# The order of scores, row passes, seeds and bites in the four-half schedule of an attention stage

**Profiler page.** One profiled execution on the slowest core, in us unless ns is written; L12 is line 12 of the kernel. 1 busy time (PEld: TensorE's weight loads), 2 busy tenths in 40 slices (PEclk: granted clock), 3 DMA queues, 4 the chain that ended last, 5 costly groups with the idle time before them and its releaser, 6 DMA issues.

```text
span 1822.0 us, 29397 instructions
## 1 busy us (share of the span) xinstructions
PE 1747.6 (96%) x10380; PEld 1064.2 (58%) x10380; DVE 1209.0 (66%) x2155; ACT 1319.8 (72%) x1608; POOL 1339.0 (73%) x711
## 2 busy tenths in 40 slices
PE   7999999999999999999999999999999998999998
PEld 4555555555665455556655555556655554598887
DVE  5666666666676657766766667667666578765565
ACT  3777777776678777776677877776687867665775
POOL 2788888888677868898668778897668677642664
PEclk9999999999999999999999999999999999999999
DMA  4411111113322011133212111132222111633441
GB/s 133 154 47 42 47 42 47 41 56 102 123 82 67 26 36 47 47 105 128 76 57 66 42 47 41 56 105 62 70 69 66 33 50 59 188 117 124 147 140 36
DMA packets 142932, 137.72 MB, mean 76 GB/s; under 512 B 60740, under 2 KB 121284, under 8 KB 141764
## 3 DMA queue, kind: packets, MB, share of 16 engines
q1 hardware_dynamic: 139716, 127.38, 23.2%
q0 software_dynamic: 3072, 8.46, 1.3%
HBM read 102.70 MB, written 29.69 MB: 73 GB/s over the span
## 4 chain that ended last, share of the span: by engine, by line
PE 69%; POOL 9%; DVE 6%; issue 6%; ACT 6%; DMA 2%; SPq 1%; POOLq 0%; DVEq 0%; ACTq 0%
PE av_ps L1200 19%; PE score_ps L1184 14%; PE spare_ps L1160 8%; PE spare_ps L1144 7%; POOL prob_sum L1058 6%; PE spare_ps L441 4%; PE spare_ps L1137 4%; PE y_ps L1782 4%; PE h_ps L1753 3%; DVE max_of L1361 3%; PE spare_ps L1211 3%; ACT probs L1295 2%; DMA x<-x 1%; ACT score_ps L1303 1%; PE spare_ps L490 1%
## 5 line engine op out<-in xcount | busy, mean ns | idle before, releaser
L1058 POOL TENSOR_TENSOR prob_sum<-prob_sum,probs 128x1024 f32<-128x1024 f32 (+1 forms) x384 | 908.2, 2365 | 156.4 <-ACT probs L1295 122.8
L1361 DVE TENSOR_REDUCE max_of<-spare_ps 128x1 f32<-128x512 f32 x1024 | 656.2, 682 | 277.7 <-PE spare_ps L1160 271.6
L1295 ACT ACTIVATE probs<-score_ps 128x1024 f32<-128x1024 f32 x512 | 504.3, 1022 | 294.0 <-PE score_ps L1184 287.9
L1303 ACT ACTIVATE score_ps<-shift_all 128x1024 f32<-128x1024 f32 x510 | 509.8, 1028 | 1.0
L1200 PE MATMUL av_ps<-probs,v 128*64 128x512 f32 x2048 | 495.3, 604 | 0.5 <-ACT probs L1295 0.5
L1160 PE MATMUL spare_ps<-k_hi,q_hi 64*128 64x512 f32 x1024 | 236.5, 455 | 36.9 <-DVE max_of L1361 31.4
L1200 PEld LDWEIGHTS av_ps<-probs,v 128*64 128x64 f32 x2048 | 127.0, 136 | 232.1 <-issue 193.6
L1160 PEld LDWEIGHTS spare_ps<-k_hi,q_hi 64*128 64x128 f32 x1024 | 99.2, 184 | 256.9 <-issue 206.2
L1054 POOL TENSOR_TENSOR prob_sum<-probs 128x1024 f32<-128x1024 f32 (+1 forms) x64 | 150.4, 2350 | 128.1 <-ACT probs L1295 128.0
L1184 PE MATMUL score_ps<-q_hi,k_hi 64*128 64x512 f32 x1024 | 215.1, 413 | 7.7 <-ACT score_ps L1303 7.3
L1184 PE MATMUL score_ps<-q_hi,k_lo 64*128 64x512 f32 x1024 | 203.5, 390 | 0.0
(11 more groups left out here) (279 smaller groups left out, 2299.4 us busy)
## 6 DMA issues: line engine op xcount, KB each, us to landing
shift_all<-shifts SPq DMA_DIRECT2D x64, 512.0 KB, 3.9
o_transposed<-sums SPq DMA_DIRECT2D x64, 256.0 KB, 3.0
v<-in_L_ffn_W_dram SPq DMA_DIRECT2D x16, 1024.0 KB, 5.8
o_in<-o_transposed SPq DMA_DIRECT2D x28, 512.0 KB, 4.2
w_raw<-in_L_attn_Wq_dram SPq DMA_DIRECT2D x64, 64.0 KB, 2.4
w_raw<-in_L_attn_Wk_dram SPq DMA_DIRECT2D x64, 64.0 KB, 2.2
wv_raw<-in_L_attn_Wv_dram SPq DMA_DIRECT2D x32, 128.0 KB, 3.3
shifts<-neg_rows SPq DMA_DIRECT2D x256, 1.0 KB
```

The costliest lines, as they stand in the source:

```text
L1058: pool.tensor_tensor(out, out, probs[:, n % RING, heads], ALU.add).then_inc(prob_added, 1)
L1295: act.activation(probs[:, n % RING], score_ps[n % 2][:, :, :], ACT.Exp).then_inc(probs_ready, 1)
L1303: act.activation(score_ps[n % 2][:, :, :], shift_all[:, u % 2], ACT.Copy).then_inc(seeded, 1)
L1361: dve.tensor_reduce(max_of[:, u % 2, kh, j, hd:hd + 1], bank[:, :], AX.X, ALU.max).then_inc(pass_read, 1)
```

**Timings so far.**

| what | value |
|---|---|
| median of 3 runs | 1822.86 us |
| profiled execution, its own time | 1823.77 us |
| span of its profile | 1822.0 us |
| TensorE (PE) busy | 1747.6 us, 96% |
| VectorE (DVE) busy | 1209.0 us, 66% |
| ScalarE (ACT) busy | 1319.8 us, 72% |
| GpSimd (POOL) busy | 1339.0 us, 73% |
| PE idle before a pass, ended by DVE's maxima | 31.4 us in 76 waits |
| PE idle before a score, ended by ACT's seed | 7.3 us |

**Computes.**

```python
q = jnp.einsum('bnd,hde->bhne', query, Wq) * scale
k = jnp.einsum('bmd,hde->bhme', query, Wk)
v = jnp.einsum('bmd,hde->bhme', query, Wv)
logits = jnp.einsum('bhne,bhme->bhnm', q, k)
attn = jax.nn.softmax(logits, axis=-1)
out = jnp.einsum('bhnm,bhme->bnhe', attn, v)
```

**Change tried.** The four lines of the table are put in another order; each keeps its number of steps of each kind. Every line now writes each pair of scores as score, score, seed, seed, pass, with no pass, bite or other work between. For TensorE, which takes no part in a seed, the order changes in the first two lines; the third keeps its order apart from the "early" work, which now comes before or after one other step, and the last has its "late" work behind a pass instead of ahead of it. The work done is the same.

```diff
--- before.py
+++ after.py
@@ -656,10 +656,10 @@
 FIRST_BITES = ([("q", 0, 0), ("k", 0, 0), ("k", 0, 1), ("q", 0, 1)] + [("v", 0, m) for m in range(4)] + [("q", 1, 0)])
 
 STEPS = tuple(tuple(line.split()) for line in (
-    "early av av av pass score score seed pass seed sum av pass recip score pass score late bite seed bite seed",
-    "norm bite score pass score pass av seed pass early seed av score score seed pass late av av seed",
-    "av pass score score seed seed pass av sum early pass score seed score pass recip late bite av seed av",
-    "pass norm score score seed seed pass early bite bite av pass score score late seed pass av av av seed"))
+    "early av av av pass score score seed seed pass sum av recip pass score score seed seed pass late bite bite",
+    "bite norm pass score score seed seed pass early av av pass score score seed seed pass late av av",
+    "av pass score score seed seed pass early av sum pass score score seed seed pass bite late av recip av",
+    "pass norm score score seed seed pass early bite bite av pass score score seed seed pass late av av av"))
 
 
 def bites_of(g, quarter, pairs):
```

**Estimate beforehand.** TensorE, busy about 97% of the attention stage, was taken as the bound, so only its waits could change: -15.5 - 3 + 9.3 + 12 = about +3 us, so 1826 us, with a range of 1812 to 1838 us.

**Effect.** The kernel now needs 1.0% more time.

The changed kernel takes 1841.82 us, the median of 4 runs (1839.41 to 1842.67), against 1822.69 us before. The ratio is 1.0104 with a 95% interval of 1.0087 to 1.0122: 1% slower, outside the range of the prediction.

The account below looks back on a forecast made before the run.

Parts of the forecast that it names:

- the chain's own VectorE and ScalarE shares stay off the path otherwise: Attention stage: VectorE's and ScalarE's own work adds no further time, both being a quarter to a third free; no us given.
- Two short waits per cycle removed, 15.5 us: Passes after a single score no longer wait for VectorE's maxima, 0.24 and 0.26 us per cycle; 15.5 us saved over 31 cycles.
- A new wait of 0.5 us in 25 cycles, 12 us, behind three projections in a row: Pass behind three projections waits about 0.5 us for the k projections' banks, in 25 cycles without a projection between; 12 us added.
- Second scores late by 0.15 us twice per cycle, 9.3 us: Two more score pairs per cycle stand behind a short filling, second score 0.15 us late; 9.3 us added over 31 cycles.
- A pass ahead of the "late" route work, 3 us saved: A pass that now stands ahead of the "late" route work should save about 3 us more, by estimate.
- The sum without recip: Whole change: -15.5 - 3 + 9.3 + 12 = about +3 us, so 1826 us.

**Why the prediction was wrong.**

The kernel became 19 us slower because recip, VectorE's reciprocal of a softmax sum and the transpose that spreads it (0.24 + 0.71 us), went to the end of the third line. There it stands behind the "low part" of a q projection (what VectorE subtracts after ScalarE has converted the high part), and in the changed order ScalarE converts that projection only after both "seeds" (its refills of the two score banks). VectorE takes its work in order, so it read the row maxima of the next "pass" (a product that is there only for its row maxima) about 0.9 us later, and TensorE had no free bank for the pass behind the next score pair. With recip alone put back, the changed kernel took 1822.4 us against 1823.3 us before.

**The step that failed: "the chain's own VectorE and ScalarE shares stay off the path otherwise, since both have a quarter to a third of their time free."** The prediction weighed TensorE's order and what frees its banks in the first two lines, and gave recip no term. A mean share of free time says nothing about one place in the cycle. In a usual cycle of the changed kernel's trace VectorE's low part ended at 210.06 us, recip and its transpose filled the time to 210.97 us, and TensorE needed a bank at 211.11 us, which the 0.68 us of one maximum made impossible. The cost was 0.58 us at the pass and 0.24 us at the projection behind it; over 31 cycles, with those that have route work ("early" and "late", the work of the later layers), it was 20.6 us.

**Two short waits per cycle removed, 15.5 us: right.** In the trace of the kernel before they make 15.8 us, and the changed kernel has one of each left, 1.3 us.

**A new wait of 0.5 us in 25 cycles, 12 us, behind three projections in a row: the sum came out by luck.** The trace shows 11.7 us in 30 waits, ended by the low part of k, but in the usual cycle the wait is 0.1 us. In the cycle near 230 us TensorE's second score made way at 229.50 us; TensorE could have begun the pass at 234.36 us (the third projection's start at 232.84 us and the 1.52 us that it took before the change), 4.9 us later and not 4.6 us, and the low part ended at 234.43 us, 4.9 us later and not 5.05 us. The sum is made by six cycles with route work, 1.3 to 1.7 us each and 8.3 us together, which the forecast did not single out. The forecast blamed the seeds that ScalarE takes ahead of the conversions. With the conversions ahead of the seeds again the wait was still 8.7 us and the time 1839.1 us, not told apart from 1841.8 us. Only in three of the six cycles did it fall (from 1.3 to 0.2 us); in the other three VectorE was at 3 us of route work, and in the usual cycle the last k projection's conversion and low part take about as long as the one projection that hides them. Before the change a score stood between the third projection and the pass, and hid the rest.

**Second scores late by 0.15 us twice per cycle, 9.3 us: oversized.** In the first two lines they do come late (0.37 us after the product before, where 0.23 us is the least), about 8 us in sum over the trace. But the second scores of the third line, late before (0.36 us in the usual cycle for one of its two pairs), are now on time (0.23 us), nearly 6 us less in sum.

**A pass ahead of the "late" route work, 3 us saved: it came, and larger.** This is the last pass of the fourth line. From the start of that line's third score to the first score of the next cycle, TensorE took 273.2 us in 31 cycles before and 266.1 us after, 7.1 us less; with recip put back it was 267.8 us, and with only the first two lines changed 273.1 us. About half is a wait for maxima at the next line's first pass, 3.5 us before and none after. The third line gave much of it back. There the "early" work went ahead of an av step and the sum, and new waits of 3.4 us for ScalarE's x2T appeared at its third pass: from the line's first score to its third TensorE took 150.8 us, against 147.1 us with only the first two lines changed. In that line a projection and the "late" work changed places for TensorE too, which the account of the change leaves out; from its third score on no cost of that is seen.

**The sum without recip: near, and in part by luck.** The whole change with recip in its old place was equal to before (0.9996, 1822.4 against 1823.3 us), where the forecast was +3 us. The first two lines alone took 1820.0 us against 1821.8 us (ratio 0.9989); the terms that belong to them (-15.5, +9.3 and +12 us) gave +6 us. Other waits took the place of the 15.8 us that were removed: at the pass behind the three projections, and at two places that the forecast did not have, GpSimd's sums, where TensorE's waits grew from 5.1 to 11.1 us, and the pass behind the first score pair of the third line, from 1.9 to 8.0 us. GpSimd's own work is as long as before (1339.0 and 1338.3 us busy), which fits a TensorE that comes there earlier; that reading was not tried by itself.

**Two moves that work together.** Recip moved in the kernel before cost 5.7 us by the medians (ratio 1.0026); left late in the changed kernel, with q's conversion ahead of the last seed again and the first seed between the two scores as before, the time was 1828.1 us, 6 us above before. The other 13 us need the late conversion as well, and a late conversion with recip early cost nothing. The 5.7 us come from cycles with route work, where the wait before the pass is longer; which of that work does it was not tried.

The page "PSUM — Partial Sum Buffer" of the Trainium skill, section "Engine vs sequencer instructions", says that ScalarE, VectorE and GpSimd keep strictly to the order of their queues. That rule names the mechanism that the prediction left out, and the trace agrees: maxima whose bank was full by about 210 us were begun at 210.90 us, behind a transpose whose result VectorE itself used only afterwards, at 212.07 us.

**What to carry to other kernels.**

When engines share one list of steps, compare the order of each engine, not only that of the bottleneck: for each step that moved, ask what now stands behind it on its own engine and when the bottleneck needs that. Put work that nobody waits for (here the reciprocal) where its engine would wait anyway, ahead of an operation whose input comes late, never behind it. And price a wait of TensorE by the distance between the starts of its instructions, not by the idle time alone.

**What the runs showed of the hardware that was not expected.**

A short wait costs TensorE more than its idle time shows. Part of it stands in the rows: the last product of the score (start 210.88 us, 0.39 us long) lasts to 211.27 us, from which the idle time is counted, but products follow each other every 0.23 us there, so that without a wait the pass would have started at 211.11 us. The pass that waited shows 0.42 us idle, yet it starts 0.58 us later than in the run without the wait (1.26 against 0.68 us after the second score's start), and the projection behind it starts 0.56 us instead of 0.32 us after it. In all 0.82 us for 0.42 us shown, and over the run 20.6 us for 11.9 us more idle before that pass. Why the projection behind also starts later was not tried.
